# Bias rows added by GpSimd, as columns or as a rotated table, in place of products of length one

**Profiler page.** One profiled execution on the slowest core, in us unless ns is written; L12 is line 12 of the kernel. 1 busy time (PEld: TensorE's weight loads), 2 busy tenths in 40 slices (PEclk: granted clock), 3 DMA queues, 4 the chain that ended last, 5 costly groups with the idle time before them and its releaser, 6 DMA issues. The chain is left out here.

```text
span 2371.1 us, 42159 instructions
## 1 busy us (share of the span) xinstructions
PE 2126.9 (90%) x15112; PEld 1783.4 (75%) x15112; DVE 1378.1 (58%) x2694; ACT 1121.6 (47%) x2248; POOL 489.7 (21%) x402
## 2 busy tenths in 40 slices
PE   4775999999887998579899999987989999999898
PEld 1553999999545885267699999956758999997577
DVE  6453777777325444731577777734446777775366
ACT  1232666666322442321466666523336666664244
POOL 2222222221011430100322222011322222220034
PEclk9687999999895998689999999997989999999789
DMA  4144010100031213421110100002211101000022
GB/s 204 31 187 156 30 43 30 43 28 0 36 141 44 79 60 132 182 110 61 74 43 30 43 28 28 0 16 71 78 73 43 44 29 42 28 14 0 18 70 80
DMA packets 32315, 145.34 MB, mean 61 GB/s; under 512 B 3760, under 2 KB 9136, under 8 KB 28848
## 3 DMA queue, kind: packets, MB, share of 16 engines
q1 hardware_dynamic: 32176, 143.53, 16.7%
HBM read 126.90 MB, written 13.90 MB: 59 GB/s over the span
## 5 line engine op out<-in xcount | busy, mean ns | idle before, releaser
L1001 ACT ACTIVATE pTh<-ps 128x512 fp32r<-128x512 f32 (+1 forms) x768 | 354.0, 520 | 384.0 <-PE ps L901 381.9
L1059 DVE TENSOR_TENSOR pTl<-ps,pTh 128x512 fp32r<-128x512 f32 (+1 forms) x768 | 415.7, 582 | 129.1 <-ACT pTh L1001 128.9
L601 PE MATMUL ps<-pTh,ch 128*128 128x256 f32 (+1 forms) x1248 | 383.4, 307 | 2.3 <-DVE pTl L1059 2.3
L602 PE MATMUL ps<-pTl,ch 128*128 128x256 f32 (+1 forms) x1248 | 348.3, 279 | 0.0
L603 PE MATMUL ps<-pTh,cl 128*128 128x256 f32 (+1 forms) x1248 | 348.1, 279 | 0.0
L601 PE MATMUL ps<-cTh,qh 128*128 128x512 f32 (+2 forms) x768 | 276.8, 360 | 15.2 <-POOL ql L855 8.1
L603 PE MATMUL ps<-cTh,ql 128*128 128x512 f32 (+2 forms) x768 | 269.1, 350 | 0.0
L602 PE MATMUL ps<-cTl,qh 128*128 128x512 f32 (+2 forms) x768 | 268.5, 350 | 0.0
L1046 DVE TENSOR_REDUCE top<-ps 128x1 f32<-128x802 f32 x192 | 189.4, 986 | 110.8 <-PE ps L603 110.8
L601 PEld LDWEIGHTS ps<-pTh,ch 128*128 128x128 f32 (+1 forms) x1248 | 235.1, 188 | 16.2 <-DVE pTl L1059 12.3
L602 PEld LDWEIGHTS ps<-pTl,ch 128*128 128x128 f32 (+1 forms) x1248 | 235.7, 189 | 0.0
(11 more groups left out here) (344 smaller groups left out, 3675.5 us busy)
## 6 DMA issues: line engine op xcount, KB each, us to landing
w<-l1f_w_in SPq DMA_DIRECT2D x16, 1024.0 KB, 8.4
raw<-ctxT_in SPq DMA_DIRECT2D x16, 801.0 KB, 4.3
raw<-ctx_in SPq DMA_DIRECT2D x14, 832.0 KB, 4.4
wg<-l0f_guide_in SPq DMA_DIRECT2D x10, 704.0 KB, 5.2
z<-ctx_in SPq DMA_DIRECT2D x8, 832.0 KB, 12.8
z<-z SPq DMA_DIRECT2D x8, 832.0 KB, 11.7
keys<-ctx_in SPq DMA_DIRECT2D x8, 832.0 KB, 10.5
zT<-zT SPq DMA_DIRECT2D x8, 801.0 KB, 14.7
```

The source lines that it names most:

```text
L601: pe.matmul(out, high, moving_high, start=start, stop=False)
L602: pe.matmul(out, high, moving_low, start=False, stop=False)
L1001: nc.scalar.activation(pTh[0:w, PARTS[g][0]:PARTS[g][0] + n, slot, :], ps[0:w, turned_bank[slot][g], 0:n * P].rearrange("p (k r) -> p k r" ...
L1059: dve.tensor_tensor(pTl[0:w, at, slot, :], ps[0:w, turned_bank[slot][g], 0:n * P].rearrange("p (k r) -> p k r", r=P), pTh[0:w, at, slot, : ...
```

**Old kernel.**

- time, median of 3 (lowest to highest): 2368.74 us (2363.06 to 2372.01)
- the profiled execution: 2372.82 us, span 2371.1 us
- mean granted TensorE clock: 0.922 of full speed
- TensorE matmul busy: 2126.9 us, 90%
- VectorE busy: 1378.1 us, 58%
- ScalarE busy: 1121.6 us, 47%
- GpSimd busy: 489.7 us, 21%

**Computes.**

```python
x_out = x + o @ li1_w + li1_b                    # L0 cross-attention, twice
return x_out + h @ li3_w + li3_b                 # twice
qkv = (x @ Wqkv + bqkv).reshape(B, S, 3, H, D)   # L0 self-attention; q and k are then rotated
out = attn @ Wo + bo
return out @ Wu.T + bu                           # L2 self-attention
y = jnp.einsum('bse,ef->bsf', x, W) + bias       # L3 self-attention, q, k and v
return jnp.einsum('bhst,bhtd->bhsd', attn, v).transpose(0, 2, 1, 3).reshape(b, s, EMB) @ Wd + bd
# L1 cross-attention adds bv, L1 feed-forward a bias row, L2 cross-attention bo
```

**Change tried.** The rows of the weights that held a bias in one partition now hold it in all 128 (the size is the same). GpSimd adds each to the residual for all four tiles in one instruction, issued ahead of the stage before the product. The value bias of the self-attentions is added by ScalarE as a column when it keeps the turned output. For the rotated queries and keys VectorE forms a rotated bias table once and adds it to each tile. The products of length one at these places go.

```diff
-            for engine in (nc.tensor, nc.scalar, nc.vector):
+            for engine in (nc.tensor, nc.scalar, nc.vector, nc.gpsimd):
...
-        def token_rows(src, w, take, row=None, width=D, engine="dve"):
+        def token_rows(src, w, take, width=D, engine="dve"):
 
             products = []
             for t in range(NT):
                 terms = [(src[:, k, t * P:(t + 1) * P], w[:, k, :]) for k in range(w.shape[1])]
-                if row is not None:
-                    terms.append((ones[0:1, :], row))
                 products.append((terms, P, width, engine if engine != "both" else either(t), take(t)))
...
+                            if columns is not None:
+                                for c in range(chunks):
+                                    last = nc.scalar.activation(oT[:, c, t * P:(t + 1) * P], ps[:, 6, (2 + c) * P:(3 + c) * P],
+                                                                ACT.Identity, bias=columns[:, c:c + 1])
+                                last.then_inc(out_kept, 1)
+                                return
...
+                offset, part = (sb(n, [P, 2 * D], where=own) for n in ("offset", "part"))
+                per = 4 if biases else 3
...
-                                pe.wait_ge(turned_by, 3 * (t - 1))
+                                pe.wait_ge(turned_by, per * (t - 1))
                             for k in range(KC):
                                 last = pe.matmul(ps[:, t % 2, :], xT[:, k, t * P:(t + 1) * P], wqk[:, k, :],
-                                                 start=(k == 0), stop=not biases and k == KC - 1)
-                            if biases:
-                                last = pe.matmul(ps[:, t % 2, :], ones[0:1, :], w("bqk", 1), start=False, stop=True)
+                                                 start=(k == 0), stop=(k == KC - 1))
...
+                        def by_cosine(dst, src):
+                            return dve.tensor_tensor(dst.rearrange("p (q n) -> p q n", q=2),
+                                                     src.rearrange("p (q n) -> p q n", q=2),
+                                                     w("cos").unsqueeze(1).broadcast_to([P, 2, D]), ALU.mult)
+
+                        if biases:
+                            for e in range(2):
+                                dve.tensor_tensor(pairs(offset[:], e), pairs(w("bqk"), 1 - e), table("sin", e), ALU.mult)\
+                                    .then_inc(offset_part, 1)
+                            by_cosine(part[:], w("bqk")).then_inc(offset_part, 1)
+                            dve.wait_ge(offset_part, 3)
+                            dve.tensor_tensor(offset[:], offset[:], part[:], ALU.add).then_inc(offset_part, 1)
+                            dve.wait_ge(offset_part, 4)
...
+                            by_cosine(straight[:, t % 2, :], rows).then_inc(turned_by, 1)
+                            if biases:
+                                dve.wait_ge(turned_by, per * t + 2)
+                                dve.tensor_tensor(crossed[:, t % 2, :], crossed[:, t % 2, :], offset[:], ALU.add)\
+                                    .then_inc(turned_by, 1)
...
+        def add_to_mid(t):
+            return plus(mid[:, t, :], mid[:, t, :])
+
+        def bias_on_pool(dst, src, row):
+            nc.gpsimd.tensor_tensor(dst[:], src[:], row.unsqueeze(1).broadcast_to([P, NT, D]), ALU.add)
...
-                    rows_to_norms(token_rows(oT, w.chunks("li1_w", 4), lambda t: plus(mid[:, t, :], inner[:, t, :]),
-                                             row=w("li1_b", 1)),
+                    rows_to_norms(token_rows(oT, w.chunks("li1_w", 4), add_to_mid),
                                   [(mid, xn, (), None)], [(xT, m_("ln3_g"), m_("ln3_b"))], pool=first_pool)
                     fetch_next(name + "_mlp")
+                    bias_on_pool(mid, mid, m_("li3_b"))
                     li2 = m_.chunks("li2_w", KC)
...
-                    rows_to_norms(token_rows(hT, m_.chunks("li3_w", 4 * KC), lambda t: plus(mid[:, t, :], mid[:, t, :]),
-                                             row=m_("li3_b", 1)), norms, turned, pool=last_pool)
+                    rows_to_norms(token_rows(hT, m_.chunks("li3_w", 4 * KC), add_to_mid), norms, turned, pool=last_pool)
...
+                    bias_on_pool(mid, inner, w("li1_b"))
                     self_attention(qT, kT, v, oT, HP ** -0.5, HP, maskT=w("later"))
                     tail("a1", w, oT, [(mid, inner, (inner,), (a2("ln2_g"), a2("ln2_b"))), (inner, xn, (), None)],
...
+                bias_on_pool(after, before, w(out_row))
+                self_attention(qT, kT, v, oT, dh ** -0.5, dh, columns=w("bv") if biases else None)
+                rows_to_norms(token_rows(oT, w.chunks("wo", KC), lambda t: plus(after[:, t, :], after[:, t, :])), norms,
+                              [(xT, None, None)], pool=first_split)
...
+                if row:
+                    bias_on_pool(x, x, w("bo"))
                 late_values(w("wv"), q, oT, dh, sums)
-                rows_to_norms(token_rows(oT, w.chunks("wo", per), add_to_x, row=w("bo", 1) if row else None),
-                              [(x, xn, (), None)], [(xT, None, None)])
+                rows_to_norms(token_rows(oT, w.chunks("wo", per), add_to_x), [(x, xn, (), None)], [(xT, None, None)])
...
+                bias_on_pool(x, x, w("bv"))
                 one_head_attention(q, term, context.keysT, context.keys, context.landed)
...
+                bias_on_pool(x, x, w("bias"))
                 names = "raw_ready", "hidden_ready", "y_ready", "y_kept"
...
-                inner_attention("l0a", True, True, "bo", lambda t: plus(mid[:, t, :], xn[:, t, :]),
+                inner_attention("l0a", True, True, "bo", xn, mid,
...
-            inner_attention("l2a", True, False, "bu", add_to_x, plain, held.split_first)
+            inner_attention("l2a", True, False, "bu", x, x, plain, held.split_first)
...
-            wq=chunked(heads_last(g("wq"))), li1_w=chunked(g("li1_w")), li1_b=row(g("li1_b")),
+            wq=chunked(heads_last(g("wq"))), li1_w=chunked(g("li1_w")), li1_b=spread(g("li1_b")),
```

More of the change, by code:

```diff
@@ L416, in token_rows, with values_by_head @@
                 terms = [(src[:, k, t * P:(t + 1) * P], w[:, k, :]) for k in range(w.shape[1])]
-                if row is not None:
-                    terms.append((ones[0:1, :], row))
                 products.append((terms, P, width, engine if engine != "both" else either(t), take(t)))
             return products
-        def values_by_head(src, w, dst, dh, row=None, engine="both"):
-            return token_rows(src, w, lambda t: by_head_to(dst[:, t, 0, :, 0:dh]), row=row, width=H * dh, engine=engine)
+        def values_by_head(src, w, dst, dh, engine="both"):
+            return token_rows(src, w, lambda t: by_head_to(dst[:, t, 0, :, 0:dh]), width=H * dh, engine=engine)
         def by_head_to(dst):
@@ L432, in by_head_to, with self_attention @@
             return take
-        def self_attention(qT, kT, v, oT, scale, dh, maskT=None):
+        def self_attention(qT, kT, v, oT, scale, dh, maskT=None, columns=None):
             PAIRS = H // 2
@@ L1611, in rotary_projections @@
         def rotary_projections(w, qT, kT, v, dh, biases):
-            names = ("cleared", "rows_ready", "values_ready", "turned_by", "added", "rows_turned", "kept", "values_kept")
+            names = ("cleared", "offset_part", "rows_ready", "values_ready", "turned_by", "added", "rows_turned", "kept",
+                     "values_kept")
             with ExitStack() as own, signals(nc, *names) as \
-                    (cleared, rows_ready, values_ready, turned_by, added, rows_turned, kept, values_kept):
+                    (cleared, offset_part, rows_ready, values_ready, turned_by, added, rows_turned, kept, values_kept):
                 straight = sb("straight", [P, 2, 2 * D], where=own)
@@ L1644, in values @@
                                 last = pe.matmul(ps[:, 2 + t % 2, 0:D], xT[:, k, t * P:(t + 1) * P], wv[:, k, :],
-                                                 start=(k == 0), stop=not biases and k == KC - 1)
-                            if biases:
-                                last = pe.matmul(ps[:, 2 + t % 2, 0:D], ones[0:1, :], w("bv", 1), start=False, stop=True)
+                                                 start=(k == 0), stop=(k == KC - 1))
                             last.then_inc(values_ready, 1)
@@ L1691, in _ @@
                         for t in range(NT):
-                            pool.wait_ge(turned_by, 3 * t + 3)
+                            pool.wait_ge(turned_by, per * (t + 1))
                             if t >= 2:
@@ L1960, in context_normaliser, with inner_attention @@
                                         store_rows, turn)
-        def inner_attention(name, rotary, biases, out_row, finish, norms, first_split):
+        def inner_attention(name, rotary, biases, out_row, before, after, norms, first_split):
```

(40 more changed lines are left out.)

**After the run.** The kernel now needs 1.4% less time.

The changed kernel takes 2336.8 us (median of four, 2330.43 to 2338.16) where the kernel before takes 2369.07 us; the ratio is 0.9862, 95% interval 0.9835 to 0.9889. That is 32.3 us less, inside the range of 2320 to 2350 us and 2 us from the predicted 2335 us. The profiled execution took 2335.53 us.

A forecast was written before the change was run, and what follows sets the result against it. TensorE was taken to set the pace where the change acts. Savings of 27, 7 and 2.5 us less costs of 0.7, 1.2 and 1 us gave 33.6 us, so 2335 us was predicted, range 2320 to 2350 us.

The forecast's parts named there:

- The main cause: Dense stages with normalisation: the pair of records of a bias row lies on the path of nearly every tile, 27 us.
- The price of a pair: Dense stages: 0.8 us for each of 34 tiles, from pairs of 1.22 us at the lower clock, 0.69 us at the higher.
- two normalisations: Causal attention's second dense stage: bound by VectorE, so it gains little.
- The clock: Dense stages: the higher clock taken as the commoner, from a median of 478 ns a record; no change of clock forecast.
- The sum: Whole kernel: 27 + 7 + 2.5 - 0.7 - 1.2 - 1 = 33.6 us saved.
- The rotary stage: Rotary stage: pairs go in each of four tiles, some 7 us; VectorE's extra addition, shown by the last tile, costs 0.7 us.
- The value products and the columns: Last attention loses four pairs, 2.5 us; ScalarE's two-part keeping in eight tiles adds about 0.15 us each, 1.2 us together.
- GpSimd's additions: Bias tables: ten additions of 2.5 us, hidden in front of long stages; 1 us allowed for one that isn't.
- The way to the other side: GpSimd's additions cost 25 us, VectorE's chain takes most of TensorE's gain: 2372 us; chance within 0.5% 0.06, slower 0.01.

**Why the prediction was right, and which of its terms were not.**

**The main cause.** The prediction said that the pair of records for a bias row lies on the path of nearly every tile of the ten dense stages, and put that at 27 us. With those products alone put back the kernel took 2368.63 us, against 2336.8 us without them and about 2369 us before, so 31.8 us, all of the gain, hang on them. With them put back in tiles 1 to 3 alone it took 2357.9 us. In the L2 self-attention's dense stage VectorE's addition of a later tile waited 1.40 us for TensorE before; afterwards it follows the tile before without a wait, and TensorE waits for VectorE.

**The price of a pair was mis-sized.** The prediction took 0.8 us for each of 34 tiles, from the records' own durations, 0.69 us at the higher clock and 1.22 us at the lower. What a tile lost was more. In the L1 feed-forward part's dense stage, at a clock of 0.99 with the products put back and 0.98 without, a tile took 4.45 us with its pair and 3.67 us without: 0.78 us, as the step into the pair is longer too. At the lower clock 1.15 us go from a pair's start to the next record and 0.15 us on the longer step ahead of it, 1.30 us together. The trace of before has 24 pairs at the higher clock and 16 at the lower. In two stages VectorE makes two normalisations a tile and sets the pace; their eight pairs, 8.3 us by these prices, gave back 0.9 us. The prediction had seen this of one of them, and its 34 tiles hold three of these eight. The other 32 pairs, 20 at the higher clock and 12 at the lower, come to 31.2 us by these prices, and their eight stages gave back 28.9 us. So the step that failed is the price: by this estimate 32 pairs at about 0.98 us in place of 34 at 0.8 us.

**The clock, which the prediction left as it was, moved too.** With full-length products in place of those of length one, as many records of as many columns, the kernel took 2351.24 us, 17.4 us less than with length one. In the L3 attention's dense stage the granted clock was 0.50 throughout with length one, and 0.77 with full products or 0.75 without any. By the estimate from the same traces 12 of the 18.0 us by which the ten stages differ are the pairs' own time; the 6 us that are left for the clock are within the spread of the runs, and what the clock is worth stays open.

**The sum.** The ten stages were put at 27 us and all the rest at 6.6 us (7 + 2.5 - 0.7 - 1.2 - 1). The runs gave 31.8 us and 1.1 us (-1.4 to 6.2). The two misses are of opposite sign and about equal, so that the total came within 2 us is in part luck.

**The rotary stage.** The prediction gave 7 us less 0.7 us for an extra addition of VectorE that only the last tile shows. The stage went from 25.45 to 20.09 us, 5.4 us; the addition took 0.68 us and only the last tile's turning waited for it, 1.65 us together with GpSimd's work behind it where 0.33 us stood before.

**The value products and the columns.** For the projections of the L3 attention 2.5 us were forecast and 1.5 us were measured, with the stage's granted clock at 0.92 where it was 1.00 before. Keeping the output in two instructions of ScalarE took 0.62 us for 0.38 us in one, 0.24 us a tile where 0.15 us were said.

**GpSimd's additions.** One takes 2.0 to 2.36 us, a little under the estimate of 2.5 us. The allowance of 1 us for one that isn't hidden was too small: two stages, late values of the L0 and L2 cross-attentions, grew from 28.59 to 33.04 us, 4.5 us. With the additions moved behind GpSimd's own work there the time stayed at 2334.64 us, as VectorE's small addition beside them then took 2.92 us.

**The way to the other side**, GpSimd's additions costing 25 us and VectorE's chain taking what TensorE gives back, happened in small: 4.5 us of the one, and in the two stages with two normalisations 7.4 us (8.3 by price, 0.9 given back) of the other.

The rest of the change, without the ten dense stages' products, moved the median by 1.1 us (2368.63 against 2369.74 us in the same comparison). The shares of its parts are read from stages of single profiled executions, in which the clock changes too, and stay uncertain by some us.

**What to carry to other kernels.**

Where TensorE and VectorE pass tiles to each other, look at what ends VectorE's wait before each tile, not only before the first: a small product at the end of every tile's sum is paid in each, until the other engine's chain is the longer one. A product of length one is dearer here than its columns tell, 0.78 us a pair where one of full length cost 0.44 us, and in three stages the granted clock was lower with it. Work given to GpSimd was free only where neither GpSimd's next task nor a two-operand instruction of VectorE stood beside it on the path.

**What the runs showed of the hardware.**

- Products of length one went with a lower TensorE clock in three dense stages. Their granted clocks (of full speed), one profiled execution of each kernel:

| bias rows | L1 cross-attention | L2 self-attention | L3 attention |
|---|---|---|---|
| length one in every tile, before | 0.58 | 0.56 | 0.50 |
| length one in every tile, put back | 0.56 | 0.50 | 0.50 |
| length one in tiles 1 to 3 | 0.57 | 0.78 | 0.50 |
| full length in every tile | 0.84 | 0.77 | 0.77 |
| none | 0.82 | 0.77 | 0.75 |
| none, two of GpSimd's additions moved | 0.65 | 0.78 | 0.75 |

With length one put back the L3 stage stayed at the lower level through 16.86 us in which TensorE was busy for 14.60 us; with full length it reached the higher level within 12.75 us. The 0.78 with length one in three tiles shows that such products do not always hold the level down, and the second attention's first dense stage showed 0.66 before but 0.80 with the products put back. Why the level rose or stayed is not shown.

- A pair of length one takes 1.15 us to the next record at the lower clock where a full pair takes 0.86 us, and the step into it from the record ahead is some 0.15 us longer. At the higher clock a tile with such a pair took 4.45 us, with a full pair 4.11 us and without one 3.67 us.
- VectorE's addition of two operands in SBUF, 64 columns, took 0.23 us at its shortest and 2.92 us beside a GpSimd addition of 1024 columns, and ended 0.09 us behind it, at 608.20 us. The Trainium skill, page "SBUF — State Buffer", section "Who interferes with whom", says that a VectorE instruction with two SBUF inputs contends with a GpSimd instruction that reads SBUF, and that the order of issue decides which of the two blocks. The trace agrees that they contend. The order of their starts did not decide it here: VectorE's addition began at 605.28 us, behind a GpSimd conversion of 605.20 us but 0.48 us ahead of GpSimd's addition, and still ended after that addition.
